# x kept as 128 + 64 channels with the 64 twice, and in_proj's 64-row passes issued in pairs

**Profiler page.** How to read it: one execution, slowest core, us unless ns; L and a number is a source line. 1 busy time by engine, 2 the same in 40 slices (tenths; PEclk the granted TensorE clock), 3 DMA queues, 4 the chain that set the end, 5 groups by cost and what they waited for, 6 DMA issues and landing times.

```text
span 12466.4 us, 203948 instructions
## 1 busy us (share of the span) xinstructions
PE 11136.9 (89%) x64280; PEld 6780.3 (54%) x64368; DVE 10316.1 (83%) x8503; ACT 9708.9 (78%) x20518; POOL 9757.0 (78%) x4959
## 2 busy tenths in 40 slices
PE   4999999999999999999999999999999999978777
PEld 2555555555555555555555555555555555542222
DVE  6888888888888888888888888888888888877777
ACT  5878878878878878878788878788888878856666
POOL 5888888888888888888888888888888888861110
PEclk8999999999999999999999999999999999988898
DMA  2111111111111111111111111111111111110000
GB/s 63 50 50 56 53 48 58 49 50 58 47 54 55 48 53 58 45 56 55 46 57 55 47 54 58 44 58 56 48 53 58 46 52 59 44 39 16 16 15 16
DMA packets 591687, 605.92 MB, mean 49 GB/s; under 512 B 47729, under 2 KB 580898, under 8 KB 590242
## 3 DMA queue, kind: packets, MB, share of 16 engines
q1 hardware_dynamic: 587554, 585.62, 14.6%
q0 software_dynamic: 3072, 6.30, 0.3%
HBM read 568.73 MB, written 10.49 MB: 46 GB/s over the span
## 4 chain that ended last, share of the span: by engine, by line
POOL 39%; PE 22%; issue 22%; DVE 13%; ACT 1%; POOLq 1%; DVEq 0%; DMA 0%; ACTq 0%; SPq 0%
POOL state L605 31%; DVE state L1142 6%; PE b_bank L1472 5%; PE y_bank L1485 4%; POOL exp_t L630 3%; POOL xn_rs L596 2%; PE b_bank L1669 2%; POOL dt_w L619 2%; PE y_bank L1650 2%; PE c_bank L1517 2%; DVE u_buf L1105 2%; POOL gated L612 1%; PE k_bank L1425 1%; PE f_bank L1417 1%; DVE u_buf L1113 1%
## 5 line engine op out<-in xcount | busy, mean ns | idle before, releaser
L605 POOL TENSOR_TENSOR state<-state,c_bc 128x1024 f32<-128x1024 f32 x3072 | 7640.6, 2491 | 1396.3 <-DVE state L1142 1378.9
L1142 DVE TENSOR_TENSOR_SCAN state<-decay,b_bank 128x1024 f32<-128x1024 f32 x3072 | 6991.3, 2279 | 1694.8 <-PE b_bank L1472 1643.9
L848 ACT ACTIVATE decay<-dt_w,ea 128x508 f32<-128x508 f32 x6144 | 4025.5, 708 | 228.8 <-DVE state L1142 194.6
L1472 PE MATMUL b_bank<-d_b,dtu_t 64*128 64x256 f32 x24576 | 3552.6, 408 | 388.2 <-DVE state L1142 159.7
L1485 PEld LDWEIGHTS y_bank<-ident,state 128*128 128x128 f32 x24576 | 2836.1, 143 | 1255.8 <-issue 1118.1
L1485 PE MATMUL y_bank<-ident,state 128*128 128x128 f32 x24576 | 3311.1, 278 | 8.9 <-POOL state L605 7.9
L1472 PEld LDWEIGHTS b_bank<-d_b,dtu_t 64*128 64x128 f32 x24576 | 2158.7, 189 | 1088.9 <-issue 668.9
L861 ACT ACTIVATE d_b<-id,bt 128x64 f32<-128x64 f32 x8192 | 2055.1, 335 | 0.0
L1417 PE MATMUL f_bank<-xn_rs,win 96*128 96x512 f32 x1536 | 895.4, 712 | 143.7 <-POOL xn_rs L596 138.7
L1351 DVE TENSOR_TENSOR d_b<-d_b,b_bank 128x512 f32<-128x512 f32 x1024 | 666.4, 685 | 223.6 <-PE b_bank L1669 194.5
L789 ACT ACTIVATE exp_t<-u_buf 128x512 f32<-128x512 f32 x384 | 239.4, 623 | 637.4 <-DVE u_buf L1105 637.4
(11 more groups left out here) (223 smaller groups left out, 11352.8 us busy)
## 6 DMA issues: line engine op xcount, KB each, us to landing
c_bc<-c_scratch SPq DMA_DIRECT2D x1024, 512.0 KB, 3.7
win<-in_w_in_dram SPq DMA_DIRECT2D x16, 576.8 KB, 4.3
c_scratch<-bct SPq DMA_DIRECT2D x512, 8.0 KB, 1.5
wbk<-in_w_back_dram SPq DMA_DIRECT2D x16, 288.0 KB, 4.0
xn_rs<-dt_w SPq DMA_DIRECT2D x32, 128.0 KB, 2.3
xn_rs<-state SPq DMA_DIRECT2D x32, 128.0 KB, 2.3
xn_rs<-win SPq DMA_DIRECT2D x32, 128.0 KB, 2.3
h_scratch<-c_bc SPq DMA_DIRECT2D x4, 768.0 KB, 3.5
```

The source lines that it names most:

```text
L605: pool.tensor_tensor(s_j, s_j, c_bc[:, QN * q:QN * q + QN, 2 * S * pr:2 * S * (pr + 1)].rearrange("p n (b t) -> p b n t", b=2), ALU.mult). ...
L848: act.activation(decay[:, grp % 3, :, n, 1:S], nd[:, :, 1:S], ACT.Exp, scale=ea[:, a:a + 1]).then_inc(decay_full, 1)
L1142: dve.tensor_tensor_scan(state[:, j % RS, :, :, :].rearrange("p a n t -> p (a n t)"), decay[:, j // 2 % 3, 2 * pr:2 * pr + 2, :, :].rearra ...
L1472: ins = pe.matmul(out_v, dtu_t[rows, i, 2 * pr + h, :], d_b[rows, pr, h, QN * q:QN * q + QN, :], start=True, stop=True)
```

**Old kernel.**

| what | value |
|---|---|
| time, median of 3 runs | 12485.12 us (12480.58 to 12491.51) |
| the profiled execution, its own time | 12468.17 us |
| its span in the profile | 12466.4 us |
| PE busy | 11136.9 us, 89% |
| DVE busy | 10316.1 us, 83% |
| POOL busy | 9757.0 us, 78% |
| ACT busy | 9708.9 us, 78% |
| chain that ended last | POOL 39%, PE 22%, issue 22%, DVE 13% |
| mean granted TensorE clock | 0.961 of full speed |

**Task.**

```python
def mamba_layer(x, p):                       # x: [32, 128, 192], 16 layers
    h = rmsnorm(x, nw)
    xz = einsum('blh,ch->blc', h, in_w)      # in_proj: 192 -> 2 * 384
    u, z = split(xz, 2)
    u = silu(causal_conv(u, cw, cb))
    proj = einsum('bli,ci->blc', u, xp_w)    # 48 + 16 + 16
    dt = softplus(dt_r @ dtw + dtb)
    y = selective_scan(u, dt, A, B, C, D)    # 16 states for each of 384 channels
    y = y * silu(z)
    return x + einsum('bli,hi->blh', y, ow)  # out_proj: 384 -> 192
```

**Patch.** x, its normalised copy, in_proj's weights and the norm's weights are laid out as two blocks of 128 rows: channels 0 to 127, and channels 128 to 191 twice. For each of two pairs of tiles, (0, 1) and (3, 2), the two matmuls on the 64 remaining channels are issued next to each other, one in rows 0 to 63 and one in rows 64 to 127; then comes each tile's matmul of 128 rows. Tiles 4 and 5 have a 64-row and a 128-row matmul each. The slots of issue go from 0, 2, 4, 5, 6, 8 for the tiles 0, 1, 3, 2, 4, 5 to 1 for (0, 1), 5 for (3, 2), 6 for 4 and 8 for 5. out_proj makes both blocks of 128 rows, so that the residual keeps both copies; the norm's sum takes 128 rows of the first block and 64 of the second. The layer norm of the embedding writes the 64 channels a second time.

```diff
-        x_all = sb("x_all", [KP, KT, TOK])
+        x_all = sb("x_all", [KX, KT, TOK])          # KX, KH = 128, 64
...
+                if again is not None:
+                    link(dve.tensor_tensor(again, dst[:, :, KX:H], st_rstd.unsqueeze(2).to_broadcast([128, GB, KH]), ALU.mult))
...
-                for k in range(KT):
-                    ins = pe.matmul(NORM_BANK[0:KP, :], onesm[:, :], xn[:, k, :], start=(k == 0), stop=(k == KT - 1))
+                pe.matmul(NORM_BANK[:, :], onesm[:, :], xn[:, 0, :], start=True, stop=False)
+                pe.matmul(NORM_BANK[:, :], onesm[0:KH, :], xn[0:KH, 1, :], start=False, stop=True
...
-                bank = (U_BANKS + Z_BANKS)[m]
-                for k in range(KT):
-                    ins = pe.matmul(bank[:, :], w_in_v[:, k, m * 128:(m + 1) * 128], xn[:, k, :],
-                                    start=(k == 0), stop=(k == KT - 1))
-                ins.then_inc(f_full, 1)
+
+            def in_proj(fi, *ms):
+
+                for m in ms:
+                    in_free(fi, m)
+                banks = U_BANKS + Z_BANKS
+                for r, m in enumerate(ms):
+                    rows = slice(KH * r, KH * r + KH)
+                    pe.matmul(banks[m][:, :], w_in_v[rows, 1, m * 128:(m + 1) * 128], xn[rows, 1, :],
+                              start=True, stop=False)
+                for m in ms:
+                    pe.matmul(banks[m][:, :], w_in_v[:, 0, m * 128:(m + 1) * 128], xn[:, 0, :],
+                              start=False, stop=True).then_inc(f_full, 1)
...
-                    ins = pe.matmul(OUT_BANK[0:KP, :], w_out_v[:, k, m * KP:(m + 1) * KP], gated[:, k, :],
+                    ins = pe.matmul(OUT_BANK[:, :], w_out_v[:, k, m * KX:(m + 1) * KX], gated[:, k, :],
...
-                        if j in (0, 2, 4, 5, 6, 8):
-                            in_proj(f, IN_ORDER[(0, 2, 4, 5, 6, 8).index(j)])
+                        if j == 1:
+                            in_proj(f, 0, 1)
+                        if j == 5:
+                            in_proj(f, 3, 2)
+                        if j in (6, 8):
+                            in_proj(f, 4 if j == 6 else 5)
```

More of the change, by code:

```diff
@@ L15 @@
 KT, KP = 2, 96
+KX, KH = 128, 64
 NL, IN, NST, R, KC = 16, 384, 16, 48, 4
@@ L115, in lm_tower @@
         rel_t = sb("rel_t", [128, IB, CH])
-        xn_rs = sb("xn_rs", [KP, KT + 2, CH])
+        xn_rs = sb("xn_rs", [KX, KT + 2, CH])
         bct = sb("bct", [96, CH])
@@ L124, in lm_tower @@
         win_x = sb("win", [128, KT * 2 * IN + KT])
-        win = win_x[0:KP, :]
+        win = win_x[:, :]
         wfr = sb("wfr", [128, IB * 96 + IB * (KC + 1)])
         wdt = sb("wdt", [R + 1, IN])
-        wbk = sb("wbk", [128, IB * H])
+        wbk = sb("wbk", [128, IB * KT * KX])
         alog = sb("alog", [128, IB * NST + IB])
@@ L135, in lm_tower @@
         minus_half = sb("minus_half", [128, 1])
-        onesm = sb("onesm", [KP, KP])
-        small = sb("small", [128, 6 * NB])
+        onesm = sb("onesm", [KX, KX])
         xn = xn_rs[:, 0:KT, :]
@@ L147, in lm_tower @@
         conv_b = wfr[:, o + IB * KC:o + IB * (KC + 1)]
-        w_out_v = wbk[:, 0:IB * H].rearrange("p (k m) -> p k m", k=IB)
+        w_out_v = wbk[:, :].rearrange("p (k m) -> p k m", k=IB)
         b_bank = pb("b_bank", [128, 2, 2, CH])
@@ L334, in lm_tower @@
         sq_g = dt_w[:, :, :, :].rearrange("p a i t -> p (a i t)")[:, 0:GB * H].rearrange("p (b h) -> p b h", b=GB)
-        x0_g = [d_b[:, :, :, :, :].rearrange("p a h n t -> p (a h n t)")[:, g * GB * H:(g + 1) * GB * H].rearrange(
+        x0_g = [d_b[:, :, :, :, :].rearrange("p a h n t -> p (a h n t)")[:, g * GB * KT * KX:(g + 1) * GB * KT * KX].rearrange(
             "p (b h) -> p b h", b=GB) for g in range(2)]
@@ L339, in lm_tower @@
         id_v = y_rows[:, 0:2 * NB].bitcast(I32)
+        small = state[:, :, :, :, :].rearrange("p r a n t -> p (r a n t)")[:, 3072:3072 + 6 * NB]
         st_sum, st_mean, st_var, st_ln, st_rstd = (small[:, i * GB:(i + 1) * GB] for i in range(5))
@@ L365, in lm_tower @@
         w1_c, w1_rest = dcf[:, 0:NW1], hid_f[:, 0:NW1]
-        sqx = [hid_f[0:KP, (2 + i) * KT * CH:(3 + i) * KT * CH].rearrange("p (k t) -> p k t", k=KT) for i in range(2)]
+        sqx = [hid_f[:, (2 + i) * KT * CH:(3 + i) * KT * CH].rearrange("p (k t) -> p k t", k=KT) for i in range(2)]
         w1_hi, w1_mid = (t[:, 2 * 1024:3 * 1024].bitcast(BF16) for t in (dcf, sf))
@@ L369, in lm_tower @@
         w2_v = [t[:, 0:2048].rearrange("p (b m) -> p b m", m=2 * RR) for t in (uf, df)]
-        g_parts = xn_rs[:, :, :].rearrange("p k t -> p (k t)").bitcast(BF16).rearrange(
+        g_parts = xn_rs[0:96, :, :].rearrange("p k t -> p (k t)").bitcast(BF16).rearrange(
             "p (r s t) -> p r s t", r=2, s=4)
@@ L386, in lm_tower @@
         h_in, h2, xf, sqm = (tiles(zf[:, i * TILES * H:(i + 1) * TILES * H]) for i in range(4))
-        xs = exp_t[0:KP, 0:KT, :]
+        xs = exp_t[:, 0:KT, :]
         xf_t = nf[0:KP, 0:KT * CH].rearrange("p (k t) -> p k t", k=KT)
@@ L595, in scale_x @@
                 pool.wait_ge(xr_ready, fi.count(1, 1))
-                pool.tensor_tensor(xn, xn, rs.unsqueeze(1).to_broadcast([KP, KT, CH]), ALU.mult
+                pool.tensor_tensor(xn, xn, rs.unsqueeze(1).to_broadcast([KX, KT, CH]), ALU.mult
                                    ).then_inc(xn_ready, 1)
@@ L668, in take_x @@
                 x = x_all[:, :, n.part(CH)]
-                pool.tensor_tensor(xs, x, onesm[:, 0:1].unsqueeze(2).to_broadcast([KP, KT, CH]), ALU.mult
+                pool.tensor_tensor(xs, x, onesm[:, 0:1].unsqueeze(2).to_broadcast([KX, KT, CH]), ALU.mult
                                    ).then_inc(xs_ready, 1)
@@ L739, in _ @@
                     act.wait_ge(centred, k + 1)
-                    act.activation(sq_g, (emb[:, g * GB:(g + 1) * GB, :], x0_g[g % 2])[half_ln], ACT.Square
+                    act.activation(sq_g, (emb[:, g * GB:(g + 1) * GB, :], x0_g[g % 2][:, :, 0:H])[half_ln], ACT.Square
                                    ).then_inc(squared, 1)
@@ L750, in _ @@
                         c = g * (GB // CB) + t
-                        act.activation(x_all[:, k, c * CH:(c + 1) * CH], (f_bank, k_bank)[k][0:KP, :], ACT.Copy
+                        act.activation(x_all[:, k, c * CH:(c + 1) * CH], (f_bank, k_bank)[k][:, :], ACT.Copy
                                        ).then_inc(x0_kept, 1)
@@ L763, in ln_square @@
                 need(act, xn_ready, fi.count(1, 0))
-                act.activation(rs, NORM_BANK[0:KP, :], ACT.Ln, bias=epst[0:KP, 0:1], scale=1.0 / H
+                act.activation(rs, NORM_BANK[:, :], ACT.Ln, bias=epst[:, 0:1], scale=1.0 / H
                                ).then_inc(ln_ready, 1)
@@ L1068, in link, with layer_norm @@
                 dve.wait_ge(dve_chain, chain[0])
-            def layer_norm(src, dst, k):
+            def layer_norm(src, dst, k, again=None):
                 link(dve.tensor_reduce(st_sum, src, AX.X, ALU.add))
@@ L1094, in _ @@
                     dve.wait_ge(x0_turned, (g - 1) * (GB // CB) * KT)
-                layer_norm(e, x0_g[g % 2], 2 * g + 1).then_inc(x0_ready, 1)
+                layer_norm(e, x0_g[g % 2][:, :, 0:H], 2 * g + 1, x0_g[g % 2][:, :, H:]).then_inc(x0_ready, 1)
             def tap(fi, m, k):
@@ L1158, in residual @@
                 x = x_all[:, k, g.tokens()]
-                dve.scalar_tensor_tensor(out=x, in0=OUT_BANK[0:KP, :], scalar=0.25, in1=x,
+                dve.scalar_tensor_tensor(out=x, in0=OUT_BANK[:, :], scalar=0.25, in1=x,
                                          op0=ALU.mult, op1=ALU.add).then_inc(x_ready, 1)
@@ L1385, in _ @@
                         for b in range(CB):
-                            ins = pe.transpose((f_bank, k_bank)[k][0:KP, b * S:(b + 1) * S],
-                                               x0_g[g % 2][:, t * CB + b, k * KP:(k + 1) * KP], ident[:, :])
+                            ins = pe.transpose((f_bank, k_bank)[k][:, b * S:(b + 1) * S],
+                                               x0_g[g % 2][:, t * CB + b, k * KX:(k + 1) * KX], ident[:, :])
                         ins.then_inc(x0_turned, 1)
@@ L1395, in norm_sum, with in_free @@
                     pe.wait_ge(rel_ready, fi.plus(-1).count(IB, 2))
-                for k in range(KT):
-                    ins = pe.matmul(NORM_BANK[0:KP, :], onesm[:, :], xn[:, k, :], start=(k == 0), stop=(k == KT - 1))
-                ins.then_inc(norm_full, 1)
-            def in_proj(fi, m):
+                pe.matmul(NORM_BANK[:, :], onesm[:, :], xn[:, 0, :], start=True, stop=False)
+                pe.matmul(NORM_BANK[:, :], onesm[0:KH, :], xn[0:KH, 1, :], start=False, stop=True
+                          ).then_inc(norm_full, 1)
+            def in_free(fi, m):
                 if m == 0:
@@ L1585, in turn_x @@
                 for t in range(2):
-                    for k in range(KT):
-                        c = (2 * r + t) * 128
```

(19 more changed lines are left out.)

**Forecast.** No engine alone bounds a step: at the seam TensorE waits for GpSimd's scale_x; from about slot 4 to 10 VectorE is full. 3.5 us times 128 steps, 450 us less, gives 12,030 us, between 11,820 and 12,290.

**Effect.** Change in run time: +0.5%.

The changed kernel takes 12540.97 us, median of 5 runs (12529.46 to 12544.88), beside 12480.58 us for the kernel before (median of 5, 12449.61 to 12491.51): a ratio of 1.005, with a 95% interval of 1.0037 to 1.0064. It is slower by half a per cent, where 450 us less were forecast.

A forecast was written before the change was run, and what follows sets the result against it.

The forecast's parts named there:

- the forecast of the seam: Between two steps: in_proj 0 behind drive 2 fills TensorE's 2.03 us wait for GpSimd's scale_x; drive 2 ends at about 6089.4.
- so the stretch moves up by about 3.3 us: VectorE's full stretch, about slot 4 to slot 10, starts about 3.3 us earlier, limited by ScalarE's keep_y and chain.
- Times 128 steps: Over the whole loop: a gain of 3.5 us in each of 128 steps, 450 us in all.
- The first pair's 1 us lies on the path: in_proj: overlapping half passes of two pairs save TensorE about 2 us; only the first pair's 1 us shortens the step.
- adds a few us in all: The wider residual, weights and layer norm keep their element counts per row and add a few us in all.
- The way to a slower time: u tile at slot 1, z tile at slot 5: VectorE waits about 1 us longer per step for tanh; 12,610 us, chance 0.05.

**Why the prediction was wrong.**

The main cause: the time that the change gained was taken back by one VectorE instruction that waited for GpSimd. The gain was to come at the seam, where one step's last slots give way to the next step's first. Of every two steps one starts behind the loop's branch (even) and one in the middle of an iteration (odd). In the odd steps the forecast of the seam was nearly right: issuing in_proj of tile 0 behind the next drive fills TensorE's wait for the scaled x, and scan 5 starts 3.65 us earlier, where 3.3 to 3.5 were forecast. Then silu_u of tile 0, VectorE's product that makes u out of its tanh, 0.82 us in the mean before, took 4.83, and scan 6 started 0.35 us later than before the change. With one wait more, which makes GpSimd stand aside for this instruction in the odd steps, the changed kernel takes 12271.5 us instead of 12540.97.

**The step that failed** is "so the stretch moves up by about 3.3 us", a move of all that follows. It took VectorE's full stretch behind the seam to keep its length, and put GpSimd's effect on it at nothing; between scan 5 and scan 6 that stretch grew from 4.36 to 8.36 us. VectorE, TensorE and ScalarE were followed through the seam, and of GpSimd only the scale of x. GpSimd's work there (the tail of the old step, the scale of x and the first products of the new step) stays where it was, while VectorE moves up against it. Before, GpSimd ran out of work about 12 us after the odd step's first scan, because the scans came late; after, VectorE's earlier scans feed it without a gap until 23.7 us after that scan, and silu_u falls inside that run. It reads two tensors in SBUF and works on no other memory. The taps and the gate, each with one input in PSUM, ran through the same GpSimd run at 0.75 and 0.72 us.

The Trainium skill, "SBUF — State Buffer", section "Who interferes with whom", says that a VectorE instruction with two SBUF inputs contends with a GpSimd instruction that reads SBUF, through ports that they share, and that these are an exclusive lock, where the order of issue decides who blocks. The traces agree as to which instructions suffer. They show a longer block than one instruction: silu_u began in one product, and the gate and a further product ran before it was done. A run of GpSimd is not enough for this: before the change silu_u of tile 0 began inside one too, in a gate, and got in as the gate ended.

The block also cost time behind silu_u. In the mean of 60 odd steps TensorE waited 4.3 us for the next tap, and then went on at a granted clock of about 0.50; with the wait on GpSimd it waited 0.75 us there, at 1.00, and the part of the odd step behind scan 6 was 0.43 us shorter.

**"Times 128 steps"** was wrong too: the lines that the 3.5 us were read from came from an odd step. In an even one TensorE pauses behind the branch, for 2.9 us in the mean, before the drive of slot 1, in both kernels, and in_proj's wait for x is not what holds the seam. There scan 2 came 2.7 us earlier, scan 6 1.1, and the step became 0.73 us shorter. With 64 pairs of steps, 0.73 us less in one and 1.19 more in the other make 29 of the loop's 36 us.

**"The first pair's 1 us lies on the path"** was not borne out. The half passes of 64 rows of two tiles were to overlap and so to save TensorE that time ahead of the scans. They overlap as forecast (both start at 6103.82, 0.69 us each), but with the slot of tile 0 alone scan 5 of the odd steps starts at 17.14 us, with pairs and layout at 17.21. And with the slot alone plus the same wait on GpSimd the time is 12187.2 us, against 12271.5 with pairs and layout. Of the change's three parts only the later slot of tile 0 is shown to gain: alone it makes 12427.16 us. What the pairs would give without the wider layout stays open.

**The layout "adds a few us in all"**: it adds 45. With in_proj's tiles issued singly at the old slots the kernel with the new layout takes 12524.05 us beside 12479.02 for the kernel before. Of the 31 us lost in the mixture block, 23.5 lie in its first stretch, where sums of squares over 128 and 64 rows alternate; with 128 rows in both the stretch is 19 us shorter. The 20 us that the layout adds in the loop were not traced to a line.

Together these make up the 511 us between the forecast of 12,030 us and the result, by the medians: 269 for the blocked silu_u, 84 for pairs and layout, and 157 that are left without either. In that last kernel, which has only the later slot and GpSimd's wait, the odd step is 3.19 us shorter than before the change and the even one 1.30, where 3.5 were taken for both; over 64 pairs of steps that is 161 us.

**The way to a slower time** that was named, a wait for a later tanh, was not the one that came: in the odd step of the changed kernel that the profile after shows, the tanh of tile 0 ended at 6117.03, more than a microsecond before silu_u began.

**What to carry to other kernels.**

An instruction that moves earlier meets other work than before: before a gain at one place is multiplied through a step, look at what the engines that did not move are doing at the new times, above all GpSimd under VectorE instructions with two SBUF inputs. A short wait that makes GpSimd stand aside (0.71 us in each odd step here, for 269 us in all) can be worth more than the work that it delays. Such a block shows as a longer instruction and not as idle time: compare the durations of equal instructions before and after. Where a loop's body holds several copies of a step, read each copy: the one behind the branch had another bottleneck at its start.

**What the runs showed of the hardware.**

- The block of silu_u passed over GpSimd's instruction boundaries at 6118.9 and 6120.1 and ended only when the run did; silu_u of tile 1 in the same kernel, 1.52 us, got in at a boundary. In the changed kernel and with the slot alone tile 0 took 4.83 and 4.87 us in the mean of the odd steps. In the kernel before, the changed one, the one with the slot alone and the changed one with GpSimd's wait, every silu_u that began in a gate got in as the gate ended, and every one that began in a product was held until GpSimd paused. What decides this was not tried.
- Weight loads of 64 and 128 rows in turn cost TensorE time: sixteen one-column records took 2.45 us at the full clock where sixteen of 96 rows, and sixteen of 128 in turn with 128, took 1.84, and the stretch's granted clock was 0.71 instead of 0.90 of the full 2.4 GHz (0.85 with one height).
- Behind the pause at the loop's branch TensorE mostly runs at half its clock: the granted clock was at 0.50 for some or all of the 6 us after it in 46 of 60 even steps of the changed kernel, and in 51 of 60 before. The changed kernel by windows (columns as above), the first 6 us after the pause, and the same seam inside the iteration:

```profile
6016.95:6023.00 6.05, 6.05 (x26) 4.56 (x28) 2.29 (x1) 1.79 (x8) 5.94 (x3) 0.50 0.38 116
6102.00:6108.00 6.00, 6.00 (x36) 3.46 (x35) 5.55 (x4) 4.57 (x14) 6.00 (x3) 1.00 0.37 129
```

The granted clock is 0.50, 1.2 GHz, after 3.11 us of idle time, and 1.00, 2.4 GHz, where TensorE had no such gap: 26 matmul records in one, 36 in the other. In the kernel before, the seam inside the iteration had 2.03 us of idle time, and a granted clock of 0.84 from 6090 to 6101.
